# Macaron block on eight cores: seven copies out of PSUM go from ScalarE to VectorE, the back feed-forward uses a silu table, tile 3's rows are loaded later, and all orders are new

**Trace summary.** How to read it: one execution, slowest core, us unless ns; L and a number is a source line. 1 busy time by engine, 2 the same in 40 slices (tenths; PEclk the granted TensorE clock), 3 DMA queues, 4 the chain that set the end, 5 groups by cost and what they waited for, 6 DMA issues and landing times.

```text
span 57.9 us, 2026 instructions; the slowest of 8 cores (57.4 to 57.9 us)
## 1 busy us (share of the span) xinstructions
PE 52.4 (91%) x823; PEld 39.7 (69%) x823; DVE 45.5 (79%) x131; ACT 38.5 (66%) x85; POOL 23.5 (41%) x60
## 2 busy tenths in 40 slices
PE   4999299999999999999999999999999999689930
PEld 4996289989786764565666547766769946488920
DVE  3344869996879999999898999996837249999930
ACT  0170578038887999999979899769999555424100
POOL 2990349589989896218100000032170702220000
PEclk9999999999999999999999999999999999999999
DMA  0697820000000000000000000000000000001031
GB/s 0 172 155 146 222 62 0 11 0 0 0 0 11 11 0 0 6 0 11 0 0 0 0 11 0 0 0 11 0 0 0 11 0 0 0 0 45 0 91 45
DMA packets 2217, 1.48 MB, mean 26 GB/s; under 512 B 496, under 2 KB 2208, under 8 KB 2208
## 3 DMA queue, kind: packets, MB, share of 16 engines
q1 hardware_dynamic: 1776, 1.16, 9.0%
q10 hardware_dynamic: 432, 0.20, 1.2%
HBM read 1.09 MB, written 0.26 MB: 23 GB/s over the span
## 4 chain that ended last, share of the span: by engine, by line
PE 73%; DMA 8%; DVE 7%; ACT 5%; issue 1%; SPq 1%; DVEq 0%
PE banks L366 68%; DMA x_rows<-words 8%; PE banks L398 3%; ACT L660 2%; PE banks L548 2%; DVE triples L699 2%; ACT q_shifted L644 1%; DVE ln_low L714 1%; DVE back_hu L732 1%; DVE back_h L721 1%; SPq L339 1%; ACT mixed L653 1%; SPq L338 1%; DVE x_att L782 1%; DVE attended L774 1%
## 5 line engine op out<-in xcount | busy, mean ns | idle before, releaser
L649 ACT ACTIVATE probs<-banks 128x1024 f32<-128x1024 f32 (+1 forms) x20 | 18.2, 947 | 1.4 <-PE banks L366 1.3
L757 DVE TENSOR_REDUCE m_part<-banks 128x4 f16<-128x1024 f32 (+7 forms) x16 | 15.0, 982 | 0.5 <-PE banks L366 0.5
L882 POOL TENSOR_TENSOR ln_rstd<-ln_mv,neg_rest_ 128x1 f32<-128x1 f32 x12 | 6.6, 559 | 8.2 <-DVE ln_mv L704 6.4
L366 PE MATMUL banks<-probs,v_diag 128*32 128x128 f32 x288 | 9.5, 275 | 0.0
L366 PEld LDWEIGHTS banks<-probs,v_diag 128*32 128x32 f32 x288 | 7.3, 109 | 1.4 <-issue 0.8
L882 POOL TENSOR_TENSOR inner_rstd<-inner_mv,neg_rest_ 128x1 f32<-128x1 f32 x4 | 2.2, 554 | 14.8 <-DVE inner_mv L704 14.8
L366 PE MATMUL banks<-q_shifted,k_diag 64*128 64x256 f16 x72 | 6.8, 273 | 0.1
L366 PE MATMUL banks<-k_diag,q_rows 64*128 64x512 f16 (+7 forms) x48 | 6.7, 320 | 0.1
L757 DVE TENSOR_REDUCE m_stat<-banks 128x4 f16<-128x256 f32 (+7 forms) x8 | 5.5, 745 | 0.0
L366 PE MATMUL banks<-const-bfloat16-1.0 128*128 128x128 bf16 x45 | 4.6, 291 | 0.8 <-PEq L963 0.8
L366 PEld LDWEIGHTS banks<-const-bfloat16-1.0 128*128 128x128 bf16 x45 | 4.4, 139 | 0.8 <-issue 0.8
(11 more groups left out here) (116 smaller groups left out, 120.8 us busy)
## 6 DMA issues: line engine op xcount, KB each, us to landing
wg_i<-words SPq DMA_DIRECT2D x1, 192.0 KB, 4.5
wu_i<-words SPq DMA_DIRECT2D x1, 192.0 KB, 4.8
wd_i<-words SPq DMA_DIRECT2D x1, 192.0 KB, 4.9
x_rows<-words SPq DMA_DIRECT2D x1, 128.0 KB, 4.4
out<-y SPq DMA_DIRECT2D x2, 64.0 KB, 1.7
out<-y ACTq DMA_DIRECT2D x2, 64.0 KB, 1.7
bias_f<-words SPq DMA_DIRECT2D x1, 72.0 KB, 3.9
x_rows<-words SPq DMA_DIRECT2D x1, 64.0 KB, 1.9
```

The lines of the kernel that those rows point to most:

```text
L366: return mm(ps, w, x, start=start, stop=True, skip_group_check=True)
L649: return activate(probs[w][:, e, :, 0:n, :].rearrange("p a n c -> p a (n c)"), banks("logits", w, e)[:, :, 0:2 * ROWS * n], ACT.Exp)
L757: return v.tensor_reduce(o, banks("scores", t, c)[:, :, 0:WIDE * (z - a)].rearrange("p a (u b k) -> p a b u k", b=IN_PAIR, k=KB), AX.XY, A ...
L882: return g_.tensor_tensor(ln[name]["rstd"][:, i:i + 1], ln[name]["mv"][:, i, 1:2], neg_rest_[:, :], ALU.pow)
```

**Timings so far.**

- time, median of 3 (lowest to highest): 59.16 us (59.15 to 59.26)
- the profiled execution's own time: 59.58 us
- span of its cores: 57.4 to 57.9 us
- granted TensorE clock: 1.000 on all cores
- busy TensorE, VectorE, ScalarE, GpSimd: 52.4, 45.5, 38.5, 23.5 us

**Computes.**

```python
def ffn(x):                      # hidden 384, int weights times 1/127
    gate, up = x @ wg.T, x @ wu.T
    return (silu(gate) * up) @ wd.T

def attn(x):                     # 16 query heads, 4 key/value heads, head size 8
    q, k, v = x @ Wq + bq, x @ Wk + bk, x @ Wv + bv
    p = softmax(causal(q / sqrt(8) @ k.T))
    o = layernorm(p @ v) * ln_g + ln_b
    return o @ Wo + bo

x = x + 0.5 * ffn(layernorm(x))
x = x + attn(layernorm(x))
x = x + 0.5 * ffn(layernorm(x))
```

**Patch.** Seven copies out of PSUM get a form on VectorE (`high_v` for ln3 tiles 1 and 0, `turned_v` for inner tiles 0 to 2, `m_rows_v` for unit 7, `o_copy_v` for tile 3). In the back, `tanh` with `gated` becomes `silu`, whose table is loaded directly behind the last exponential. The load of the rows of tiles 2 and 3 is split in two, tile 3's half behind the up weights. The lists of all four engines, the banks and the list of waits that are taken first (`LATEST_FIRST`) are new throughout; the number of matmuls stays.

```diff
@@ SCALAR_ORDER, last lines
-    exp.4.2 exp.5.1 exp.5.0 exp.5.2 m_rows.6 exp.6.0 exp.6.2 o_copy.2 turned.inner.0 turned.inner.1 exp.6.3 m_rows.7
-    exp.6.1 exp.7.3 turned.inner.2 exp.7.1 exp.7.0 exp.7.2 o_copy.3 high.ln3.1 high.ln3.0 high.ln3.2 tanh.back.1
-    turned.inner.3 tanh.back.2 tanh.back.0 high.ln3.3 tanh.back.3.0 tanh.back.3.1 tanh.back.3.2
+    exp.4.2 exp.5.2 m_rows.6 exp.5.1 exp.5.0 exp.6.3 exp.6.0 o_copy.2 exp.6.1 exp.6.2 exp.7.2 exp.7.3 exp.7.1 exp.7.0
+    silu_table.0 high.ln3.2 silu.back.1 turned.inner.3 silu.back.2 silu.back.0 high.ln3.3 silu.back.3.0 silu.back.3.1
+    silu.back.3.2
@@ SCALAR_ORDER, around the table of exponentials
-    silu.front.3.2 bo_all.0 k_high.0 v_copy.1 spread_copy.0 turned.ln2.2 spread_copy.1 k_high.2 q_high.2 v_copy.0
-    exp_table.0 m_rows.1 turned.ln2.3 m_rows.0 spread_copy.2 exp.1.0 m_rows.2 q_high.3 exp.0.0 v_copy.2 m_rows.3 exp.2.0
+    k_high.1 q_high.0 q_high.1 k_high.0 turned.ln2.2 spread_copy.0 q_high.2 spread_copy.1 k_high.2 exp_table.0 v_copy.1
+    v_copy.0 turned.ln2.3 m_rows.1 spread_copy.2 q_high.3 m_rows.2 exp.1.0 v_copy.2 m_rows.0 m_rows.3 exp.2.0 exp.3.1
@@ VECTOR_ORDER, first line and last lines
-    stats.ln1.0 aggr.ln1.0 stats.ln1.1 aggr.ln1.1 norm.ln1.1 norm.ln1.0 gate_more.0 stats.ln1.2 aggr.ln1.2 low.ln1.1
+    stats.ln1.0 aggr.ln1.0 stats.ln1.1 aggr.ln1.1 norm.ln1.1 norm.ln1.0 stats.ln1.2 aggr.ln1.2 gate_more.0 low.ln1.1
...
-    norm.ln3.1 norm.ln3.2 low.ln3.1 recip.3 attend.3 stats.inner.3 low.ln3.0 aggr.inner.3 gated.back.1 low.ln3.2 x_att.3
-    stats.ln3.3 aggr.ln3.3 hmul.back.1.0 gated.back.2 norm.ln3.3 gated.back.0 residual.back.1 low.ln3.3 hmul.back.2.0
-    hmul.back.0.0 gated.back.3.0 gated.back.3.1 hmul.back.3.0 gated.back.3.2 hmul.back.3.1 hmul.back.3.2 residual.back.2
-    residual.back.0 residual.back.3
+    x_att.2 aggr.ln3.0 aggr.ln3.1 stats.ln3.2 aggr.ln3.2 norm.ln3.2 norm.ln3.1 norm.ln3.0 o_copy_v.3 high_v.ln3.1 low.ln3.1
+    recip.3 attend.3 low.ln3.2 stats.inner.3 aggr.inner.3 high_v.ln3.0 hmul.back.1.0 x_att.3 stats.ln3.3 aggr.ln3.3
+    low.ln3.0 hmul.back.2.0 norm.ln3.3 residual.back.1 low.ln3.3 hmul.back.0.0 residual.back.2 hmul.back.3.0 hmul.back.3.1
+    hmul.back.3.2 residual.back.0 residual.back.3
@@ PE_ORDER, last lines
-    mix.6.2/6 mix.7.4/6 mix.7.2/6 mix.7.5/6 turn.ln3.1/7 turn.ln3.0/4 oturn.3/5 turn.ln3.2/6 gate.back.1/2 turn.inner.3/7
-    up.back.1/3 proj.3/4 gate.back.2/2 gate.back.0/5 down.back.1.0/4 turn.ln3.3/2 up.back.2/3 up.back.0/5
-    gate_up.back.3.0/4 gate_up.back.3.1/2 gate_up.back.3.2/6 down.back.2.0/3 down.back.0.0/5 down.back.3.0/4
-    down.back.3.1/4 down.back.3.2/4
+    mix.6.3/6 mix.6.5/6 mix.6.1/6 mix.7.0/6 mix.7.1/6 mix.7.3/6 turn.ln3.1/7 turn.ln3.0/0 oturn.3/1 turn.ln3.2/6
+    gate.back.1/4 turn.inner.3/7 up.back.1/1 proj.3/4 gate.back.2/5 up.back.2/1 down.back.1.0/7 gate.back.0/6 up.back.0/0
+    turn.ln3.3/1 down.back.2.0/5 gate_up.back.3.0/4 gate_up.back.3.1/1 gate_up.back.3.2/6 down.back.0.0/0 down.back.3.0/7
+    down.back.3.1/7 down.back.3.2/7
@@ loads, on SyncE
             sp.dma_start(wg_i[:, :], wg).then_inc(landed["wg"], 16)
-            sp.dma_start(x_rows[:, 2:4, :], x[2 * P:4 * P, :].rearrange("(i p) d -> p i d", p=P)).then_inc(landed["x2"], 16)
+            sp.dma_start(x_rows[:, 2, :], x[2 * P:3 * P, :]).then_inc(landed["x2"], 16)
             sp.dma_start(wu_i[:, :], wu).then_inc(landed["wu"], 16)
+            sp.dma_start(x_rows[:, 3, :], x[3 * P:4 * P, :]).then_inc(landed["x3"], 16)
             sp.dma_start(wd_i[:, :], wd).then_inc(landed["wd"], 16)
@@ VectorE, new steps
+            def high_v(name, i):
+                once.wait_ge(*after("turn", name, i))
+                return v.tensor_copy(high[name][:, i, :], bank("turn", name, i)[:, 0:P])
+
+            def m_rows_v(w):
+                once.wait_ge(*after("mq", w))
+                return v.tensor_copy(q_shifted[:, 2 * w:2 * w + 2, :, :].rearrange("p t g q -> p (t g q)"), bank("mq", w)[:, 0:2 * ROWS])
+
+            def o_copy_v(i):
+                once.wait_ge(*after(*LAST_MIX[i]))
+                return v.tensor_copy(mixed[:, i, :, :].rearrange("p x (t q) -> p x t q", q=KB), mix_sums(i).rearrange("p (t x q) -> p x t q", x=2, q=KB))
+
+            def turned_v(name, i):
+                once.wait_ge(*after("turn", name, i))
+                return v.tensor_copy(turned[name][:, i, :], bank("turn", name, i)[:, 0:P])
```

More of the change, by code:

```diff
@@ L66 @@
-    up.back.1/3 proj.3/4 gate.back.2/2 gate.back.0/5 down.back.1.0/4 turn.ln3.3/2 up.back.2/3 up.back.0/5
-    gate_up.back.3.0/4 gate_up.back.3.1/2 gate_up.back.3.2/6 down.back.2.0/3 down.back.0.0/5 down.back.3.0/4
-    down.back.3.1/4 down.back.3.2/4
+    down.front.1.0/3 down.front.0.0/0 turn.ln1.3/4 down.front.2.0/1 bias.0/0 gate_up.front.3.0/4 turn.ln2.1/1
+    gate_up.front.3.1/3 turn.ln2.0/0 gate_up.front.3.2/2 k.1/1 q.1/5 q.0/0 k.0/3 down.front.3.0/4 down.front.3.1/4
+    turn.ln2.2/6 down.front.3.2/4 q_spread.0/5 q.2/2 q_spread.1/4 scores.2.0/67 scores.3.0/01 scores.0.0/23 k.2/5 v.0/4
@@ new lines @@
+    scores.4.0/67 scores.1.0/01 v.1/5 scores.6.0/23 scores.5.0/67 turn.ln2.3/5 mq.1/4 q_spread.2/0 q.3/5 mq.2/4
+    scores.7.0/67 logits.1.0/01 scores.8.0/23 v.2/4 mq.0/5 mq.3/6 logits.2.0/01 scores.8.1/45 scores.9.1/67 scores.9.0/23
+    logits.3.1/45 scores.10.0/67 k.3/0 v.3/1 logits.3.0/23 scores.11.1/45 q_spread.3/0 mix.3.3/1 scores.10.1/67
+    logits.0.0/23 scores.11.0/45 mq.4/0 logits.2.1/67 scores.13.0/23 mix.1.0/0 mix.2.0/1 scores.12.0/67 logits.4.0/45
+    mix.2.1/1 mix.2.2/1 mix.1.1/0 mix.3.1/1 mix.0.0/0 logits.4.1/45 scores.13.1/23 scores.12.1/67 mix.3.2/1 mix.3.0/1
@@ new lines @@
+    mq.5/0 logits.4.2/45 scores.14.1/23 logits.5.2/01 oturn.1/6 oturn.0/7 mq.6/4 logits.5.1/23 logits.5.0/01
+    scores.14.0/45 mix.5.5/7 mix.4.0/7 mix.4.3/7 mix.5.4/7 mix.5.2/7 scores.15.0/23 logits.6.3/45 scores.15.1/01 mix.4.4/7
+    mix.4.2/7 mix.5.0/7 logits.6.0/45 logits.6.1/23 mix.4.1/7 mix.5.1/7 mix.5.3/7 turn.inner.0/6 turn.inner.1/0 mq.7/1
+    wo_mean.0/4 oturn.2/5 logits.6.2/67 logits.7.2/01 logits.7.3/23 turn.inner.2/5 proj.0/4 proj.1/6 proj.2/7
+    logits.7.1/45 logits.7.0/01 mix.6.2/6 mix.6.6/6 mix.7.5/6 mix.7.7/6 mix.7.4/6 mix.7.6/6 mix.6.0/6 mix.7.2/6 mix.6.4/6
@@ L69 @@
+    mix.6.3/6 mix.6.5/6 mix.6.1/6 mix.7.0/6 mix.7.1/6 mix.7.3/6 turn.ln3.1/7 turn.ln3.0/0 oturn.3/1 turn.ln3.2/6
+    gate.back.1/4 turn.inner.3/7 up.back.1/1 proj.3/4 gate.back.2/5 up.back.2/1 down.back.1.0/7 gate.back.0/6 up.back.0/0
+    turn.ln3.3/1 down.back.2.0/5 gate_up.back.3.0/4 gate_up.back.3.1/1 gate_up.back.3.2/6 down.back.0.0/0 down.back.3.0/7
+    down.back.3.1/7 down.back.3.2/7
 """
 SCALAR_ORDER = """
-    gate_weights.0 high.ln1.1 high.ln1.0 up_weights.0 silu.front.1 high.ln1.2 silu.front.0 down_weights.0 silu.front.2
@@ L72 @@
-    q_weights.0 bq_scaled.0 high.ln1.3 turned.ln2.1 silu.front.3.0 turned.ln2.0 silu.front.3.1 q_high.1 k_high.1 q_high.0
-    silu.front.3.2 bo_all.0 k_high.0 v_copy.1 spread_copy.0 turned.ln2.2 spread_copy.1 k_high.2 q_high.2 v_copy.0
-    exp_table.0 m_rows.1 turned.ln2.3 m_rows.0 spread_copy.2 exp.1.0 m_rows.2 q_high.3 exp.0.0 v_copy.2 m_rows.3 exp.2.0
-    spread_copy.3 k_high.3 exp.3.1 exp.2.1 v_copy.3 m_rows.4 exp.3.0 wo_g.0 exp.4.1 o_copy.0 exp.4.0 m_rows.5 o_copy.1
-    exp.4.2 exp.5.1 exp.5.0 exp.5.2 m_rows.6 exp.6.0 exp.6.2 o_copy.2 turned.inner.0 turned.inner.1 exp.6.3 m_rows.7
@@ L77 @@
-    exp.6.1 exp.7.3 turned.inner.2 exp.7.1 exp.7.0 exp.7.2 o_copy.3 high.ln3.1 high.ln3.0 high.ln3.2 tanh.back.1
-    turned.inner.3 tanh.back.2 tanh.back.0 high.ln3.3 tanh.back.3.0 tanh.back.3.1 tanh.back.3.2
+    high.ln1.1 gate_weights.0 high.ln1.0 up_weights.0 silu.front.1 high.ln1.2 silu.front.0 down_weights.0 q_weights.0
+    silu.front.2 bq_scaled.0 high.ln1.3 bo_all.0 turned.ln2.1 silu.front.3.1 turned.ln2.0 silu.front.3.0 silu.front.3.2
+    k_high.1 q_high.0 q_high.1 k_high.0 turned.ln2.2 spread_copy.0 q_high.2 spread_copy.1 k_high.2 exp_table.0 v_copy.1
@@ L79 @@
+    v_copy.0 turned.ln2.3 m_rows.1 spread_copy.2 q_high.3 m_rows.2 exp.1.0 v_copy.2 m_rows.0 m_rows.3 exp.2.0 exp.3.1
+    k_high.3 v_copy.3 exp.3.0 spread_copy.3 exp.0.0 m_rows.4 exp.2.1 exp.4.0 wo_g.0 o_copy.0 exp.4.1 o_copy.1 m_rows.5
+    exp.4.2 exp.5.2 m_rows.6 exp.5.1 exp.5.0 exp.6.3 exp.6.0 o_copy.2 exp.6.1 exp.6.2 exp.7.2 exp.7.3 exp.7.1 exp.7.0
+    silu_table.0 high.ln3.2 silu.back.1 turned.inner.3 silu.back.2 silu.back.0 high.ln3.3 silu.back.3.0 silu.back.3.1
+    silu.back.3.2
 """
@@ L91 @@
-    stats.ln3.3 aggr.ln3.3 hmul.back.1.0 gated.back.2 norm.ln3.3 gated.back.0 residual.back.1 low.ln3.3 hmul.back.2.0
-    hmul.back.0.0 gated.back.3.0 gated.back.3.1 hmul.back.3.0 gated.back.3.2 hmul.back.3.1 hmul.back.3.2 residual.back.2
-    residual.back.0 residual.back.3
+    stats.ln1.0 aggr.ln1.0 stats.ln1.1 aggr.ln1.1 norm.ln1.1 norm.ln1.0 stats.ln1.2 aggr.ln1.2 gate_more.0 low.ln1.1
+    low.ln1.0 norm.ln1.2 up_more.0 stats.ln1.3 aggr.ln1.3 low.ln1.2 hmul.front.1.0 hmul.front.0.0 norm.ln1.3
```

(66 more changed lines are left out.)

**After the run.** Change in run time: +1.1%.

The changed kernel takes 59.89 us (median of 4 runs, 59.82 to 59.97) against 59.21 us (59.15 to 59.37). The ratio is 1.011, with a 95% interval of 1.0084 to 1.0136: a small loss, but clear of the scatter.

The account below looks back on a forecast made before the run. TensorE, busy 91% of the span, was taken to set the pace, so only closing its gaps counted. 0.25 + 0.6 + 0.15 = 1.0 us, less 0.1 us, took 59.16 to 58.26 us; predicted 58.3 us, range 57.7 to 59.1.

Parts of the forecast that it names:

- the account of the start: Before the first gate matmuls: halving the load of token rows lets them begin earlier, counted as 0.25 us.
- The strongest way to slower: Series copies and table load delay the back over 0.6 us, the middle's order costs as much: 59.5 us; slower, chance 0.13.
- copies in series: On VectorE, mixed copy, high half and low half now follow one another; 0.1 us was taken off the gain.
- The back: From 47.2 to 55.1 us: six VectorE products go, paths to down matmuls shorten, TensorE waits less; 0.6 us gained.
- The back's table load: Silu table, about 1.28 us, between the last exponential and ScalarE's next cast: nearly all hidden in idle time.
- The middle: Exponential table load, 1.28 us on the chain at 18.60 us, now comes ahead of two value copies: may give 0.15 us.

**Why the prediction was wrong.**

The prediction was 58.3 us (57.7 to 59.1), faster with a chance of 0.79. The kernel took 59.89 us against 59.21 us.

**Main cause.** The new GpSimd order computes the first two reciprocal deviations of ln1, the first normalisation, 0.61 us later. The first transposes wait for them, so TensorE, which had warmed up with 37 matmuls, idles for 0.70 us at 4.9 to 5.6 us. On two of the eight cores of the profiled execution its clock then stayed at the 1.2 GHz level until about 9.65 us, with gate and up matmuls 0.107 us apart and not 0.056, and those cores ended at 58.1 us and not 56.7. By their spans, 10 of 32 core executions lagged so. The slowest of eight cores is the time. With seven warming matmuls moved ahead of the transposes, to fill the gap, and nothing else edited, no core of 32 lagged and the time was 58.66 us, 1.5% less than the kernel before beside it (59.58 us). With the new start of GpSimd's order alone put into the kernel before, 13 of 32 lagged and it took 60.58 us, 1.7% more.

**The step that failed** is the account of the start. It looked at the load of the rows of tile 2, the statistics and the cast on VectorE, and counted 0.25 us for the smaller load. It left out that GpSimd's list was new as well, and it took TensorE's matmuls at one speed, though what stands before the gates is a warm-up whose effect a gap can undo. On the undisturbed cores, those that did not lag, the late powers alone held the first gate matmul back to 6.70 to 6.72 us, against 6.44 to 6.92 us before: core 0 lost 0.10 us, and core 6, the slowest before and the one that the prediction read, gained 0.20. With the two powers put first and the rest of the change kept, the gates started at 6.26 to 6.53 us on seven of eight cores. So the quarter of a microsecond for the load was there to be had, and the place of the powers took it. The changed kernel's chain of waits runs through five GpSimd setup steps, where the one before began with the load.

**The strongest way to slower** was sought in the back (three copies in series, a table load in the way) and in the order of the middle. Neither came near its price. The range rested on small mistakes in the sum and had no room for a loss that comes whole or not at all.

**The back: right, and somewhat under-sized.** The forecast was 0.6 us from shorter paths to the down matmuls, less 0.1 us for copies in series. From the mixed copy (the copy of the last attention tile out of PSUM, where the back begins) to the last result, core 0 took 8.91 us before and 8.14 us after, 0.77 us less. TensorE's wait of 0.8 us for the hidden product (silu times up) is gone. That this came from the tanh's products going and not from the new order of the tail was not tried apart.

**The back's table load: right.** It ran from 45.13 to 46.41 us, and ScalarE's next step, at 47.35 us, waited 0.94 us more for a transpose.

**The middle: the mechanism failed, and the size is luck.** The forecast was 0.15 us from loading the exponential table ahead of two value copies. From the first gate matmul to the mixed copy core 0 took 39.73 us before and 39.59 us after, 0.14 us less. But that comes from the front: from the first gate to the first down matmul it took 2.58 us before and 2.34 us after, and with GpSimd's order alone changed, so that the gates start at the same 6.70 us, 2.54 us. From the first down matmul to the mixed copy it took 37.15 us before and 37.25 us after. The table load did leave the chain, running at 17.49 us and not at 18.33, but the first exponential started at 21.34 us and not at 20.79. Which of the new orders holds it back stays open.

**The sum for an undisturbed core 0:** +0.10 to the first gate, -0.24 to the first down matmul, +0.10 to the mixed copy and -0.77 behind it make -0.81 us, from 57.5 to 56.7 us; the forecast was -0.9 us. The total is near it, though the terms for the start and the middle did not come as forecast. What the time missed is that not all eight cores are undisturbed.

**What to carry to other kernels.**

Treat the first work of TensorE as one stretch: if its input comes later, put the warming matmuls ahead of it, or the gap may cost more than its own length (here 0.7 us of idle time cost 1.4 us on a third of the core executions). Two cores that were already at the 2.4 GHz level took gaps of 0.86 and 1.19 us there without harm. A reordered list of an idle engine deserves the first look, since it feeds every start. On a kernel that is timed by its slowest of eight cores, look at the spread of spans before any chain: a loss that struck a third of the core executions (10 and 13 of 32) struck every one of the eight runs of those two kernels.

**What the runs showed of the hardware that was not expected.**

- The profile's granted clock does not show a rise that has not come. It reads 1.00 from the first microsecond on core 1 of the changed kernel, through matmuls 0.107 us apart; only a fall stands in it, as 0.57 and 0.50 on core 2 in a run with the two powers put first. The spacing of equal matmuls tells the level. The Trainium skill, "TensorE: Matmul & The Clock Gate", section "Seeing it yourself", warns that the clock's trace events are unreliable and wants them cross-checked; these rows agree.
- The cores of one execution reach the 2.4 GHz level at different times. In the kernel before, the 37 warming matmuls took 3.95 us on core 6 (the last ones already fast) and 4.11 us on core 7, which was still slow for the eight behind the transposes (1.06 us). In no profile here was a core that had been fast before the gap slow at the transposes behind it.
- The same idle gap, 0.70 us before the transposes, hit core 1 and passed core 0 of one execution, with all earlier instructions of TensorE within 0.01 us of each other. What tells these two apart is in no view of the trace; it stays open.
- The clock can also fall again. With the two powers put first, core 2 idled 0.61 us before the transposes and 1.13 us between them and the first gates, though its matmuls had already run 0.056 us apart; the granted clock was then 0.50. This was seen once. A wait of 1.03 us in the second place alone (kernel before) and waits of 0.86 and 0.41 us in the two places (gap filled, core 6) did not bring it.
